# Eigenvectors from the pivots of the last search round, and the side work of an eigensolver in another order

## Chip, cores and metric

The kernel runs on the 8 cores of one Trainium2 chip. The batch of 128 graphs is split, 16 to a core, and each core solves the same small eigenproblem for itself; no core talks to another. The time is device microseconds of the slowest core.

## What is computed

`adj` is 120x120, `x` is 128x120x512. Two residual layers follow each other, each with a layer norm and a ReLU in front. The first needs the eigenvectors U of a normalised Laplacian of `adj`; the second mixes rows with two gram matrices of learned projections.

```python
Ln = dinv[:, None] * (jnp.diag(degv) - A) * dinv[None, :]
_, U = jnp.linalg.eigh(Ln)
agg = jnp.einsum('vn,bvd->bnd', U, h)            # h = relu(layernorm(x))
out = jax.nn.relu(agg @ W1 + b1) @ W2 + b2       # then an attention block gives z
x = x + jnp.einsum('nv,bvd->bnd', U, z) + z
# second layer: z_l = h W_lang', z_g = h W_grav', row-normalised causal gram matrices K,
x = x + (K @ (h @ W_V.T)) @ W_O.T
```

## The kernel before

A core works in three parts. **Part one** (to about 361 us) brings the Laplacian to tridiagonal form by 118 Householder steps and collects their product `qt`. **Part two** (to about 569 us) finds the eigenvalues and eigenvectors of the tridiagonal matrix. **Part three** runs the two layers over the 16 graphs in quads. The change lies in part two, function `eigensolver` from line 403 on, and in the helpers that `build` hands to it.

*The search on VectorE.* The tridiagonal matrix is folded: the lanes of the upper half run the pivot recurrence from the top, those of the lower half from the bottom, 60 rows each (`fold_d`, `fold_e2`). One round tries a set of shifts for each lane, 16 in round 0 and 2 x 12 in rounds 1 and 2, and fills `table[lane, row, shift]` with pivots (lines 632 to 642): per row and for each of two groups a reciprocal and a multiply-add. GpSimd writes the table's start values from row `HEAD` on (line 464). When the 59 steps are through, VectorE marks the negative pivots (`negative`, line 651), TensorE counts them over both halves (`tri_b`, line 501, and `tri_a`, line 504), and VectorE turns the counts into new lower edges (lines 658 to 680). After round 0 there is a ranking besides (lines 665 to 672). After round 2 each lane knows its eigenvalue `lamc` (line 683).

*The vectors on VectorE.* From `lamc` the kernel factorises T - lambda anew, from the top and from the bottom at once, one column at a time: 119 steps of two reciprocals (line 719) and two multiply-adds (line 722). The 13 operations of `aside` are woven in. Then the twisted factorisation picks its row (lines 729 to 758) and two refinements (`REFINE = 2`, lines 760 to 774) follow, each of four scans. `z` is complete at line 775. What follows, signs of the parts, the turn with `qt` and the scaling (lines 777 to 827), is unchanged.

*The side work.* TensorE and ScalarE use the time beside the search for work that part three needs. `PREP_OF` names five weight parts per section: products of W_lang (0) and W_grav (1), the transposed W_O (2), W_V folded into it in a high and a low part (3), small weights (4). `GRAPHS_OF` names the graphs whose first layer norm, ReLU, transposes and product with W1 are made: 0 to 2, 3 to 5, 6 to 10 beside rounds 0, 1 and 2, and 11 to 15 beside the factorisation. TensorE's queue has a round's side work ahead of that round's counts (`beside_round`). For a graph ScalarE runs the relu (line 1057), the statistics of the next graph (lines 1035 and 1037), the copy of the transposes (line 1062) and the copy of the product (line 1065); GpSimd makes mean, variance and shift between them (`pool_scale`, lines 1044 to 1052); TensorE transposes (line 1071) and multiplies (line 1077). GpSimd's queue has the table of a round ahead of the statistics of the next graphs.

Of the kernel before, what the change touches and what calls it, by code (L numbers as in the profile page):

```python
# [17 lines left out]
P = 128  # L18
# [8 lines left out]
ROUNDS = 2  # L27
REFINE = 2
# [4 lines left out]
ASIDE_FROM = 4  # L33
# [8 lines left out]
GRAPHS_OF = [range(0, 3), range(3, 6), range(6, 11), range(11, B)]  # L42
PREP_OF = [(0,), (1,), (2,), (3, 4)]
# [17 lines left out]
def eigensolver(nc, outer, ctx, adj, keep, front, prep):  # L61
# [139 lines left out]
    col_less = sb("col_less", [N, N])  # L201
    s_fixed = sem("s_search_constants")
    with ExitStack() as own:
# [96 lines left out]
        def _(dve):  # L300
# [12 lines left out]
            V.tensor_scalar(col_less[:, :], keep.col_index[0:N, 0:N], -float(N), None, ALU.add).then_inc(s_fixed, 1)  # L313
            dve.wait_ge(s_fixed, 5)
            V.tensor_copy(pair_b[:, :], pair[:, :]).then_inc(s_fixed, 1)
            V.tensor_scalar(bottom[:, :], top[:, :], -1.0, 1.0, ALU.mult, ALU.add).then_inc(s_fixed, 1)
            dve.wait_ge(s_fixed, 7)
            V.scalar_tensor_tensor(index[:, 0:1], bottom[:, :], -float(HALF_N), keep.lane[0:N, :], ALU.mult, ALU.add)\
                .then_inc(s_fixed, 1)
            dve.wait_ge(s_fixed, 8)  # L320
            V.tensor_scalar(index[:, 1:2], index[:, 0:1], float(HALF_N), None, ALU.add).then_inc(s_fixed, 1)
            V.tensor_scalar(grid_base[:, :], index[:, 0:1], float(GRID), 1.0, ALU.mult, ALU.add).then_inc(s_fixed, 1)
            dve.wait_ge(s_fixed, 10)
# [84 lines left out]
    s_tinv, s_piv = ([sem(f"s_{n}_{side}") for side in ("top", "bottom")] for n in ("pivot_inverse", "pivot"))  # L408
# [11 lines left out]
    piv = [sb(f"pivots_{side}", [N, N]) for side in ("top", "bottom")]  # L420
    pinv = [sb(f"pivot_inv_{side}", [N, N]) for side in ("top", "bottom")]
    after_zero, zero_fix = sb("after_zero", [N, N]), [sb(f"zero_fix_{side}", [N, N]) for side in ("top", "bottom")]
    dls, gam, gam_low, key = (sb(n, [N, N]) for n in ("diag_shift", "gamma", "gamma_low", "key"))
    hot, wide_coef = sb("hot", [N, N]), [sb(f"coef_{side}", [N, N + 1]) for side in ("top", "bottom")]
    coef = [wide_coef[0][:, 1:N + 1], wide_coef[1][:, 0:N]]
    coef_before, coef_after = wide_coef[0][:, 0:N], wide_coef[1][:, 1:N + 1]
    scale_d, scale_b, fwd, bwd, rhs = (sb(n, [N, N]) for n in ("scale_d", "scale_bottom", "fwd", "bwd", "rhs"))
# [4 lines left out]
    with ExitStack() as own:  # L432
# [9 lines left out]
        @block.scalar  # L442
        def _(act):
            front.act_stats(act, 0)
            for section in range(ROUNDS + 2):
                for part in PREP_OF[section]:
                    prep.act[part](act)
                for g in GRAPHS_OF[section]:
                    front.act_graph(act, g)

            act.wait_ge(s_tp, 3)
            nc.scalar.activation(zl[:, :], ps_c[0:N, 0:N], ACT.Copy).then_inc(s_zt, 1)
            act.wait_ge(s_tp, 4)
            nc.scalar.activation(z_back[:, :], ps_a[0:N, 0:N], ACT.Copy).then_inc(s_back, 1)

        @block.gpsimd
        def _(pool):
            prep.pool(pool)
            scaled = 0
            for it in range(ROUNDS + 1):  # L460
# [8 lines left out]
                until = min(GRAPHS_OF[it].stop + 1, B)  # L469
                for g in range(scaled, until):  # L470
                    front.pool_scale(pool, g)
                scaled = until
# [7 lines left out]
        def _(pe):  # L480
# [5 lines left out]
            def beside_round(section):  # L486

                for part in PREP_OF[section]:
                    prep.pe[part](pe)
                for g in GRAPHS_OF[section]:  # L490
                    front.pe_graph(pe, g)

            beside_round(0)
            for it in range(ROUNDS + 1):
# [25 lines left out]
                beside_round(it + 1)  # L520

            pe.wait_ge(s_tail, 1)
# [6 lines left out]
            pe.wait_ge(s_tail, 2)  # L529
# [5 lines left out]
        def _(dve):  # L535
# [62 lines left out]
            def beside_pairing(it):  # L598
# [5 lines left out]
                elif it == 1:  # L604
                    also(V.tensor_scalar(after_zero[:, :], noff2[:, :], PIVOT_INV_MAX, None, ALU.mult))
# [7 lines left out]
                elif it == 2:  # L613
                    also(V.reciprocal(after_zero[:, :], after_zero[:, :]))

            for it in range(ROUNDS + 1):
# [28 lines left out]
                also(V.reciprocal(qi[:, 0:wide], end))  # L647
                link(V.tensor_scalar(middle[:, 0:wide], end, top[:, 0:1], HUGE, ALU.mult, ALU.min))
# [24 lines left out]
                else:  # L673
# [5 lines left out]
                    link(V.tensor_reduce(ranks[:, :], total[:, 0:wide].rearrange("p (a k) -> p a k", a=2), AX.X, ALU.add))  # L679
# [1218 lines left out]
```

## Time and profile before

| | |
|---|---|
| median of the runs shown | 912.99 us (911.88 to 914.09) |
| the profiled execution: its time | 913.83 us |
| its span, slowest core | 911.8 us |
| the spans of the eight cores | 904.2 to 911.8 us |
| part two on the slowest core | about 361 to 569 us |

The page and all answers are of core 7, the slowest. In the timelines times count from the start of its span; an instruction's duration overlaps the start of the next one on its engine where that one does not wait for it. PE is TensorE, DVE VectorE, ACT ScalarE, POOL GpSimd. PEclk is the granted clock of TensorE as a share of 2.4 GHz.

### The profile page before, as it was taken

Reading aid. Unit: us, or ns where it says so; the run is one execution under the profiler, and the core shown is the slowest. Engines: PE = TensorE matmul, PEld = TensorE weight load, DVE = VectorE, ACT = ScalarE, POOL = GpSimd, SP = SyncE. Lnnn points to the kernel's source line nnn. Section 1 sums busy time; section 2 is a strip of 40 time slices with the busy share of each in tenths; the row PEclk is TensorE's granted clock in tenths of the full one; section 3 lists DMA queues with packets and bytes.
Section 4 is the critical chain, followed back from the end, with each engine's and each line's share of the span. In section 5 each row is a group of like instructions: output and inputs, shape, how many; then the busy total and the mean of one; then the engine's idle time right before and its main releaser. Section 6 shows DMA issues by size and latency. Waiting matters only on the chain. (4 is left out here: it accounts for less than half of the span.)

```text
span 911.8 us, 15842 instructions; the slowest of 8 cores (904.2 to 911.8 us)
## 1 busy us (share of the span) xinstructions
PE 758.7 (83%) x3886; PEld 531.6 (58%) x3886; DVE 706.2 (77%) x4874; ACT 336.8 (37%) x1057; POOL 208.0 (23%) x712
## 2 busy tenths in 40 slices
PE   0699999999999998547454856888999999999897
PEld 0576666667777776335342334445775777577575
DVE  1589999999999998989999998466367547636615
ACT  0244444444444444233350142225334433333331
POOL 0245555555444444111220011000000000000000
PEclk9869999999999999757555975798999999999999
DMA  8300000000000000012000000300000200200101
GB/s 170 96 2 1 3 2 1 2 2 2 1 3 1 2 2 2 6 41 93 0 1 0 1 0 1 87 1 1 1 0 1 87 1 1 86 1 1 42 2 44
DMA packets 11222, 18.08 MB, mean 20 GB/s; under 512 B 2441, under 2 KB 3075, under 8 KB 11131
## 3 DMA queue, kind: packets, MB, share of 16 engines
q1 hardware_dynamic: 11131, 17.07, 7.0%
q8 instruction: 32, 0.52, 0.2%
q14 instruction: 59, 0.48, 0.2%
HBM read 13.14 MB, written 3.93 MB: 19 GB/s over the span
## 5 line engine op out<-in xcount | busy, mean ns | idle before, releaser
L58 PE MATMUL hh_warm<-idle 128*128 128x256 bf16 x610 | 112.3, 286 | 20.9 <-DVE junk L308 20.9
L58 PEld LDWEIGHTS hh_warm<-idle 128*128 128x128 bf16 x610 | 52.3, 102 | 38.9 <-DVE junk L308 21.1
L641 DVE SCALAR_TENSOR_TENSOR pivot_table<-q_inv,fold_noff,pivot_table 120x12 f32<-120x12 f32 (+1 forms) x354 | 68.7, 236 | 0.0
L287 ACT ACTIVATE y_scaled<-hh_y,off_and_ab_inv 120x119 f32<-120x119 f32 (+58 forms) x118 | 36.8, 312 | 74.3 <-DVE junk_y L370 74.3
L268 PE MATMUL hh_matrix<-u_row,vn_row 1*120 1x120 f32 x236 | 56.5, 320 | 7.8 <-DVE u_row L390 4.9
L1379 POOL TENSOR_TENSOR rs<-ve,half_power 120x1 f32<-120x1 f32 x16 | 8.8, 548 | 227.6 <-DVE ve L1719 227.6
L636 DVE RECIPROCAL q_inv<-pivot_table 120x12 f32<-120x12 f32 (+1 forms) x354 | 59.6, 209 | 0.1
L279 ACT ACTIVATE hh_c_norm<-hh_c_s,half_power 120x1 f32<-120x1 f32 x118 | 34.8, 295 | 61.6 <-DVE junk L336 61.6
L252 PE MATMUL hh_y<-mat_a,hh_c_xcol 120*120 120x120 f32 x236 | 55.9, 320 | 1.2 <-POOL hh_c_xcol L223 1.2
L268 PEld LDWEIGHTS hh_matrix<-u_row,vn_row 1*120 1x120 f32 x236 | 34.3, 183 | 38.6 <-DVE u_row L390 38.6
L215 POOL TENSOR_TENSOR qt<-qt,q_add 120x120 f32<-120x120 f32 x118 | 53.0, 449 | 15.4 <-ACT q_add L297 8.8
L1077 PE MATMUL front_y<-w,front_ht 128*120 128x128 f32 x128 | 32.9, 438 | 18.6 <-ACT front_ht L1062 18.6
L252 PEld LDWEIGHTS hh_y<-mat_a,hh_c_xcol 120*120 120x120 f32 x236 | 34.9, 187 | 19.1 <-ACT mat_a L293 10.7
L264 PE MATMUL hh_matrix<-mat_a,ident 120*120 120x120 f32 x236 | 45.4, 275 | 0.0
L269 PE MATMUL hh_matrix<-vn_row,u_row 1*120 1x120 f32 x236 | 44.8, 270 | 0.0
L1077 PEld LDWEIGHTS front_y<-w,front_ht 128*120 128x120 f32 x128 | 27.9, 315 | 24.3 <-ACT front_ht L1062 24.3
L297 ACT ACTIVATE q_add<-hh_r,hh_c_vcn 120x120 f32<-120x120 f32 x118 | 42.0, 356 | 0.2
L293 ACT ACTIVATE mat_a<-hh_matrix 120x118 f32<-120x118 f32 (+58 forms) x118 | 26.0, 220 | 41.6 <-PE hh_matrix L269 41.6
L1583 ACT ACTIVATE prob<-bank,nmax 128x256 f32<-128x256 f32 x64 | 29.5, 473 | 27.5 <-DVE nmax L1691 27.5
L221 POOL TENSOR_TENSOR hh_c_alpha<-row_even,nudges 120x1 f32<-120x1 f32 x59 | 21.9, 372 | 63.8 <-DVE row_even L387 35.5
L1615 ACT ACTIVATE z_t<-bank 128x480 f32<-128x480 f32 x32 | 18.0, 576 | 48.7 <-PE bank L1499 24.1
L1188 PE MATMUL w_t<-wo_full_t,raw 128*128 128x512 f32 x64 | 31.5, 638 | 4.8 <-ACT wvo_hi L1212 2.7
(459 smaller groups left out, 2207.1 us busy)
## 6 DMA issues: line engine op xcount, KB each, us to landing
front_x<-in_x SPq DMA_DIRECT2D x1, 3840.0 KB, 24.0
x<-in_x SPq DMA_DIRECT2D x16, 240.0 KB, 4.2
out<-x SPq DMA_DIRECT2D x16, 240.0 KB, 2.8
raw<-in_L_gnn_W_lang SPq DMA_DIRECT2D x1, 1024.0 KB, 7.4
raw<-in_L_gnn_W_grav SPq DMA_DIRECT2D x1, 1024.0 KB, 5.3
raw<-in_L_gnn_W_O SPq DMA_DIRECT2D x1, 1024.0 KB, 5.4
raw<-in_L_gnn_W_V SPq DMA_DIRECT2D x1, 1024.0 KB, 7.9
w<-in_L_gnn_W SPq DMA_DIRECT2D x2, 256.0 KB, 24.4
```

Source lines behind the costliest of these rows:

```text
L58: nc.tensor.matmul(bank[:, 0:WARM_COLUMNS], idle[:, 0:P], idle[:, 0:WARM_COLUMNS], start=True, stop=True)
L215: G.tensor_tensor(qt[:, :], qt[:, :], q_add[:, :], ALU.subtract).then_inc(hh["qt"], 1)
L252: nc.tensor.matmul(ps_y[0:N, 0:N], c["xcol"][:, 0:1].to_broadcast([N, N]), mat[:, 0:N], start=True, stop=True).then_inc(hh["y"], 1)
L264: nc.tensor.matmul(ps_m[0:N, 0:N], ident[0:N, 0:N], mat[:, 0:N], start=True, stop=False)
L268: nc.tensor.matmul(ps_m[0:N, 0:N], vn_row[:, :], u_row[:, 0:N], start=False, stop=False)
L269: nc.tensor.matmul(ps_m[0:N, 0:N], u_row[:, :], vn_row[:, 0:N], start=False, stop=True).then_inc(hh["upd"], 1)
L279: A(c["norm"][:, :], c["s2"][:, :], ACT.Sqrt, bias=keep.half_power[0:N, 4:5]).then_inc(hh["norm"], 1)
L287: A(ys[:, rest], ps_y[0:N, rest], ACT.Copy, scale=pair_inv[:, 0:1]).then_inc(hh["ys"], 1)
L297: A(q_add[:, :], ps_r[0:N, 0:N], ACT.Copy, scale=c["vcn"][:, 0:1]).then_inc(hh["qm"], 1)
L636: V.reciprocal(qinv[g][:, 0:per], table[:, i - 1, part[g]]).then_inc(s_inv[g], 1)
L641: V.scalar_tensor_tensor(table[:, i, part[g]], qinv[g][:, 0:per], fold_e2[:, i - 1:i], table[:, i, part[g]], ALU.mult, ALU.add).then_inc(s ...
L1077: last = nc.tensor.matmul(front.yb[0:N, 0:HID], htf[:, c, :], w1[:, c, :], start=(c == 0), stop=(c == DC - 1))
```

## The change

1. The last round's table already holds pivots of T - shift for shifts next to the eigenvalue. VectorE chooses, for each lane and half, the shift just below the eigenvalue (`chosen`, `pick`), takes its 60 pivots out of the table (`picked`, `kept`), and TensorE brings the two halves to the lane of their eigenvalue with four products against half-identities (`unfold`, made by ScalarE at the start of part two).
2. The factorisation, the choice of the twisted row and the two refinements go. In their place stand one reciprocal of all pivots, a 2x2 system for the middle pair and five solves (`SOLVES = 5`), each of an inward scan, a scaling, the middle pair and an outward scan.
3. All 16 graphs and all weight parts now lie beside the three rounds (`SIDE_OF`); nothing is left beside the vectors.
4. Within a graph ScalarE does the relu of the next graph and the statistics of the one after it between the two copies, and TensorE the next graph's transposes behind the products.
5. The high product of a value weight stays in its bank and the low part is added to it, where before the high product was computed twice.

```diff
-GRAPHS_OF = [range(0, 3), range(3, 6), range(6, 11), range(11, B)]
-PREP_OF = [(0,), (1,), (2,), (3, 4)]
+SIDE_OF = [[("weight", 0)] + [("graph", g) for g in range(0, 6)],
+           [("weight", 1)] + [("graph", g) for g in range(6, 12)],
+           [("weight", 2), ("weight", 3), ("weight", 4)] + [("graph", g) for g in range(12, B)]]
+SCALED_BY = [7, 13, B]
...
@@ scalar
-            front.act_stats(act, 0)
+            for side in range(2):
+                rows = slice(side * HALF_N, (side + 1) * HALF_N)
+                for a in range(2):
+                    mine, other = (slice(k * HALF_N, (k + 1) * HALF_N) for k in (a, 1 - a))
+                    nc.scalar.activation(unfold[side][a][:, mine], ident[0:N, rows], ACT.Copy)
+                    nc.scalar.activation(unfold[side][a][:, other], ident[0:N, rows], ACT.Copy, scale=0.0).then_inc(s_unfold, 1)
+            front.act_begin(act)
@@ tensor
+            front.pe_begin(pe)
             beside_round(0)
...
+                    pe.wait_ge(s_unfold, 4)
+                    pe.wait_ge(s_kept, 1)
+                    for side in range(2):
+                        for a in range(2):
+                            last = nc.tensor.matmul(ps_c[0:N, side * HALF_N:(side + 1) * HALF_N], unfold[side][a][:, :],
+                                                    kept[:, a, :], start=(side == 0 and a == 0), stop=(a == 1),
+                                                    skip_group_check=True)
+                    last.then_inc(s_natural, 1)
+                else:
+                    beside_round(it + 1)
@@ vector, after the last round's counts
+                    if it == ROUNDS:
+                        also(V.tensor_scalar(chosen[:, :], ranks[:, :], 1.0, None, ALU.max))
...
+            for a in range(2):
+                also(V.tensor_scalar(pick[:, a, :], steps_row[:, :], chosen[:, a:a + 1], -0.5, ALU.is_equal, ALU.add))
+            link(V.scalar_tensor_tensor(picked[:, :, :],
+                                        pick[:, :, :].rearrange("p a s -> p (a s)").unsqueeze(1).to_broadcast([N, HALF_N, WIDEST]),
+                                        2.0 * HUGE, table[:, :, :], ALU.mult, ALU.min))
+            V.tensor_reduce(kept[:, :, :].rearrange("p a i -> p i a"), picked[:, :, :].rearrange("p i (a s) -> p i a s", a=2),
+                            AX.X, ALU.max).then_inc(s_kept, 1)
...
-            for i in range(1, N):
-                    V.reciprocal(pinv[k][:, before[k]:before[k] + 1], piv[k][:, before[k]:before[k] + 1]).then_inc(s_tinv[k], 1)
-                    V.scalar_tensor_tensor(piv[k][:, here[k]:here[k] + 1], pinv[k][:, before[k]:before[k] + 1],
-                                           noff2[:, noff_at[k]:noff_at[k] + 1], piv[k][:, here[k]:here[k] + 1],
-                                           ALU.mult, ALU.add).then_inc(s_piv[k], 1)
...
-            for turn in range(REFINE):
...
+            dve.wait_ge(s_natural, 1)
+            also(V.scalar_tensor_tensor(zero_fix[:, :], ps_c[0:N, 0:N], -HUGE, after_zero[:, :], ALU.is_le, ALU.mult))
+            link(V.reciprocal(pinv[:, :], ps_c[0:N, 0:N]))
+            link(V.scalar_tensor_tensor(pinv[:, :], pinv[:, :], PIVOT_INV_MAX, zero_fix[:, :], ALU.min, ALU.add))
+            link(V.tensor_tensor(coef, noff_in[:, :], pinv[:, :], ALU.mult))
...
+            for turn in range(SOLVES):
+                if last_turn:
+                    also(V.tensor_reduce(size, outward[:, :], AX.X, ALU.max, apply_absolute_value=True))
+                if turn:
+                    also(V.tensor_tensor_scan(inward[:, :], coef_before, outward[:, :], 0.0, ALU.mult, ALU.add))
+                if last_turn:
+                    also(V.reciprocal(size, size))
+                link(V.scalar_tensor_tensor(inward[:, :], inward[:, :], size if last_turn else GROWTH, pinv[:, :],
+                                            ALU.mult, ALU.mult))
+                link(V.tensor_tensor(joint[:, :], inward[:, swapped], pair_coef, ALU.mult))
+                link(V.scalar_tensor_tensor(inward[:, near], inward[:, near], grown, joint[:, :], ALU.mult, ALU.add))
+                link(V.tensor_tensor_scan(outward[:, ::-1], coef[:, ::-1], inward[:, ::-1], 0.0, ALU.mult, ALU.add))
@@ one graph on ScalarE
+            def act_begin(act):
+                act_stats(act, 0)
+                act_relu(act, 0)
+                act_stats(act, 1)
             def act_graph(act, g):
-                act.wait_ge(fr["shift"], g + 1)
-                nc.scalar.activation(hf[:, :], xf[:, g, :], ACT.Relu, bias=fcol("shift", g),
-                                     scale=fcol("rstd", g)).then_inc(fr["h"], 1)
-                if g + 1 < B:
-                    act_stats(act, g + 1)
                 act.wait_ge(fr["t"], g + 1)
                 nc.scalar.activation(htf[:, :, :], ...).then_inc(fr["ht"], 1)
+                if g + 1 < B:
+                    act_relu(act, g + 1)
+                if g + 2 < B:
+                    act_stats(act, g + 2)
                 act.wait_ge(fr["y"], g + 1)
@@ one graph on TensorE
             def pe_graph(pe, g):
                 pe.wait_ge(fr["ht"], g + 1)
                 for c in range(DC):
                     last = nc.tensor.matmul(front.yb[0:N, 0:HID], htf[:, c, :], w1[:, c, :], start=(c == 0), stop=(c == DC - 1))
                 last.then_inc(fr["y"], 1)
+                if g + 1 < B:
+                    pe_begin(pe, g + 1)
@@ value weights on TensorE
+                for part, c in PASSES:
+                    bank_ = prep.bank[c % 2]
+                    if part == "high":
+                        pe.wait_ge(s_wv, before + PASS_OF["low", c - 2] if c >= 2 else before)
+                        for r in range(DC):
+                            last = nc.tensor.matmul(bank_[:, :], raw2[:, r, c * P:(c + 1) * P], wo_full[:, r, :],
+                                                    start=(r == 0), stop=(r == DC - 1))
+                    else:
+                        pe.wait_ge(s_wv, before + PASS_OF["high", c])
+                        last = nc.tensor.matmul(bank_[:, :], minus[:, :], wvo[0][:, c, :], start=False, stop=True,
+                                                skip_group_check=True)
```

## Rows read from the trace of the kernel before

**Rows 1.** The page's first line: span, instructions and the spans of the eight cores.

```profile
span 911.8 us, 15842 instructions; the slowest of 8 cores (904.2 to 911.8 us)
```

**Rows 2.** Stretches: two search rounds, then factorisation with refinement; columns in first line.

```profile
core 7: us, PE busy (x) PEld busy (x) DVE busy (x) ACT busy (x) POOL busy (x), PEclk, DMA share, GB/s
...
411.90:448.10 36.20, 20.27 (x71) 14.03 (x70) 36.06 (x243) 12.12 (x35) 6.38 (x16) 0.69 0.18 59
...
452.30:488.50 36.20, 16.21 (x67) 12.66 (x65) 36.06 (x243) 15.48 (x37) 9.13 (x26) 0.55 0.00 1
...
492.60:560.90 68.30, 49.17 (x136) 26.19 (x136) 67.50 (x538) 19.95 (x45) 5.44 (x20) 0.77 0.00 1
```

**Rows 3.** Timeline, TensorE: weight part, products, counts, value weights; idle in brackets.

```profile
371.82 5.46 PE L1157 MATMUL w_t<-raw 128*128 128x128 f32 x16 [9.60 <-issue]
...
401.01 2.06 PE L1077 MATMUL front_y<-w,front_ht 128*120 128x128 f32 x8 [1.12 <-ACT front_ht L1062]
...
402.87 1.01 PE L501 MATMUL tri_b<-negative_pivots,pair_bf 120*120 120x480 bf16 x2
...
448.11 1.46 PE L501 MATMUL tri_b<-negative_pivots,pair_bf 120*120 120x480 bf16 x3 [6.55 <-DVE negative_pivots L651]
...
488.48 1.46 PE L501 MATMUL tri_b<-negative_pivots,pair_bf 120*120 120x480 bf16 x3 [8.30 <-DVE negative_pivots L651]
...
499.80 3.70 PE L1188 MATMUL w_t<-wo_full_t,raw 128*128 128x512 f32 x8 [0.69 <-ACT wvo_hi L1212]
```

**Rows 4.** Groups by line, VectorE: busy us, mean ns of one, idle before.

```profile
L722 DVE SCALAR_TENSOR_TENSOR pivots_bottom<-pivot_inv_bottom,noff_row,pivots_bottom 120x1 f32<-120x1 f32 x119 | 25.5, 214 | 0.0
```

**Rows 5.** Timeline, VectorE, last round's counts to z: start us, us, line, operation.

```profile
490.21 0.18 DVE L658 TENSOR_SCALAR total<-tri_a 120x24 f32<-120x24 f32 x1 [0.68 <-PE tri_a L504]
...
492.09 0.27 DVE L682 TENSOR_SCALAR scal<-low_edge,bottom_half,widths 120x1 f32<-120x1 f32 x1
...
492.65 0.28 DVE L710 TENSOR_SCALAR pivots_top<-diag_row,eigenvalue 120x120 f32<-120x120 f32 x1
...
560.56 0.28 DVE L775 TENSOR_TENSOR z<-z,z_low 120x120 f32<-120x120 f32 x1
```

**Rows 6.** Groups by line and form, VectorE, 362 to 570 us.

```profile
L665 DVE TENSOR_TENSOR below_it<-total,col_index 120x1920 f32<-120x1920 f32 x1 | 2.2, 2159 | 0.0
...
L667 DVE TENSOR_REDUCE rank<-below_it 120x120 f32<-120x1920 f32 x1 | 2.2, 2153 | 0.0
...
L614 DVE RECIPROCAL after_zero<-after_zero 120x120 f32<-120x120 f32 x1 | 0.9, 896 | 0.0
...
L761 DVE TENSOR_TENSOR_SCAN fwd<-coef_top,rhs 120x120 f32<-120x120 f32 x2 | 0.8, 407 | 0.1
...
L766 DVE TENSOR_TENSOR fwd<-fwd,bwd 120x120 f32<-120x120 f32 x2 | 0.6, 283 | 0.1
```

**Rows 7.** Timeline, ScalarE, 360 to 590 us.

```profile
370.51 0.72 ACT L1037 ACTIVATE front_squares<-front_x,front_minus 120x512 f32<-120x512 f32 x1 [7.93 <-POOL front_minus L1044]
...
387.35 0.81 ACT L1057 ACTIVATE front_h<-front_x,front_shift,front_rstd 120x512 f32<-120x512 f32 x1
...
392.67 0.80 ACT L1057 ACTIVATE front_h<-front_x,front_shift,front_rstd 120x512 f32<-120x512 f32 x1
...
425.95 0.81 ACT L1057 ACTIVATE front_h<-front_x,front_shift,front_rstd 120x512 f32<-120x512 f32 x1
...
453.84 0.80 ACT L1057 ACTIVATE front_h<-front_x,front_shift,front_rstd 120x512 f32<-120x512 f32 x1
...
532.25 1.28 ACT L1246 ACT_TABLE_LOAD   x1
...
533.74 0.80 ACT L1057 ACTIVATE front_h<-front_x,front_shift,front_rstd 120x512 f32<-120x512 f32 x1
```

**Rows 8.** Timeline, GpSimd, the second graph's statistics.

```profile
394.16 0.19 POOL L1044 TENSOR_TENSOR front_minus<-front_sum,half_power 120x1 f32<-120x1 f32 x1 [2.84 <-ACT front_squares L1035]
...
396.44 0.19 POOL L1052 TENSOR_TENSOR front_shift<-front_minus,front_rstd 120x1 f32<-120x1 f32 x1
```

More of the change, by code:

```diff
@@ L27 @@
 ROUNDS = 2
-REFINE = 2
+SOLVES = 5
+GROWTH = 2.0 ** 12
 WIDEST = max(GRID, 2 * SHIFTS)
@@ L443, in _ @@
         def _(act):
-            front.act_stats(act, 0)
[L445 to L449, printed above, removed]
+            for side in range(2):
[5 more added lines that the diff above has]
+            front.act_begin(act)
+            for section in SIDE_OF:
+                for kind, k in section:
+                    if kind == "weight":
+                        prep.act[k](act)
+                    else:
+                        front.act_graph(act, k)
             act.wait_ge(s_tp, 3)
@@ L486, in beside_round @@
             def beside_round(section):
[L488 to L491, printed above, removed]
+                for kind, k in SIDE_OF[section]:
+                    if kind == "weight":
+                        prep.pe[k](pe)
+                    else:
+                        front.pe_graph(pe, k)
+            front.pe_begin(pe)
             beside_round(0)
@@ L775, in _ @@
-            V.tensor_tensor(z[:, :], z[:, :], zl[:, :], ALU.add).then_inc(s_tail, 1)
-            dve.wait_ge(s_tail, 1)
+            also(V.tensor_scalar(cut[:, tops, 0:CUTS], cut[:, tops, 0:CUTS], lamc[:, 0:1], None, ALU.subtract))
+            link(from_middle())
+            also(V.reciprocal(cut[:, tops, 0:CUTS], cut[:, tops, 0:CUTS]))
+            link(V.tensor_tensor(ends, ends, ends, ALU.mult))
+            also(V.tensor_tensor(cut[:, tops, 0:CUTS], cut[:, tops, 0:CUTS], cut[:, 4:6, 0:CUTS], ALU.mult))
@@ L1072, in pe_graph @@
                 last.then_inc(fr["t"], 1)
+            def pe_graph(pe, g):
                 pe.wait_ge(fr["ht"], g + 1)
@@ L1236, in take_value_weights @@
             def take_value_weights(act):
-                for c in range(DC):
-                    for part in wvo:
-                        take(act, part[:, c, :], P, D)
+                for part, c in PASSES:
+                    act.wait_ge(s_wpe, taken[0] + 1)
+                    nc.scalar.activation(wvo[0 if part == "high" else 1][:, c, :], prep.bank[c % 2][:, :], ACT.Copy)\
+                        .then_inc(s_wv, 1)
+                    taken[0] += 1
             def take_small(act):
```

165 lines of the change are left out of this document (61 added, 104 removed).

## The prediction, made before the change was run

> **What bounds the kernel now.** I read the page first, then the stretches of the solver, then the timelines of the four engines inside it. The page's first line [rows 1] gives the profiled execution's span, 911.8 us; its time was 913.83, so 2.0 us lie around the span. The median of the runs shown is 912.99, 0.84 lower than that execution. I make the sum against 913.83 and take 0.84 off at the end.
>
> The solver's middle part is VectorE's. In search rounds 1 and 2 VectorE is busy 36.06 of 36.20 us, and in the stretch of the factorisation and refinement 67.50 of 68.30 us [rows 2]. TensorE is busy 16 to 20 us of each of those two rounds: its products for the counts wait 6.55 and 8.30 us for VectorE's signs [rows 3]. So here a VectorE instruction taken away is time taken away, and side work on TensorE, ScalarE and GpSimd costs nothing until TensorE comes late to the counts of a round. In round 0 it already does not wait: the counts start the moment the third graph's products have gone in [rows 3].
>
> **What goes.** The factorisation is two chains of 119 steps; 119 of its multiply-adds on one of two sides stand in [rows 4], 214 ns each. I take the whole path instead of single instructions: from the first look at the last round's counts (490.21) to the end of z (560.56 + 0.28) are 70.6 us [rows 5]. All that the change puts in their place lies between the same two points.
>
> **What comes.** From 490.21 to the eigenvalue's first operation, 492.09, nothing changes: 1.9 us, plus one small operation for `chosen`. The two small operations up to the eigenvalue took 0.56 together [rows 5], so 0.28 each when they wait on each other.
> - `pick`, two operations of 12 columns: 0.55.
> - `picked`, 120x1440 with one operand broadcast, and `kept`, a maximum over it. No row has them. The nearest are a 120x1920 operation with broadcast operands, 2159 ns, and a reduction of 1920 columns, 2153 ns [rows 6]; by columns 1.62 us each, 3.2 together. Above, they take the 1920-column price, 4.3; below, half of the scaled one, 1.6. I take 3.2, since the kind of operation is the same.
> - the eigenvalue: 0.56.
> - TensorE: two one-column products and four products of 60 columns that turn `kept` round. Eight instructions of 128 columns took 2.06 us [rows 3]. The four lesser ones before are four instructions, 1.0; the four new products are eight instructions, 1.0 (half the columns) to 2.06, I take 1.7. Together 2.7, in which VectorE does the seven cut operations (under 2 us by 0.28 each), so these are hidden; without that cover they cost those 2 us.
> - the pivots' inverse: a 120x120 reciprocal took 896 ns, a 120x120 operation 283, with about 0.03 until a dependent one [rows 6]. One reciprocal 0.93, three operations of 0.31, seven small ones at 0.25: 3.6.
> - five solves: two scans of 407 ns [rows 6], one 120-column operation and two small ones, 0.44 + 0.31 + 0.25 + 0.25 + 0.44 = 1.69, five times 8.45; the first scan lies under small operations (-0.44), the last solve's scaling adds 0.5: 8.5. Between 0.20 and 0.28 per small operation the solves move by 0.5 us either way.
> - two copies into z: 0.4.
>
> Sum: 1.9 + 0.55 + 3.2 + 0.56 + 2.7 + 3.6 + 8.5 + 0.4 = 21.4; with `chosen` 21.5. Against 70.6 this saves **49.1 us**, between 46.5 and 52 with the bounds above. The copies and memsets added beside rounds 1 and 2 lie under the wait for TensorE; the one copy ahead of the last round's signs costs 0.1.
>
> **What the side work then costs.** Before, five graphs and the last two weight parts lay beside the factorisation, which gave them 68.3 us [rows 2]. Now all 16 graphs must be done before the last round's counts, six, six and four beside rounds 0, 1 and 2. So I follow that chain.
>
> *One graph.* Before, ScalarE began one relu 387.35, the next 392.67: 5.32 us, since the transposes waited for the relu and the relu for the products [rows 7]. In the new order the relu of graph g+1 is followed at once by the statistics of g+2. From a relu's start (392.67) the sum goes to GpSimd's minus (394.16), then to the square, and GpSimd's shift ends at 396.44 + 0.19 [rows 7, 8]; with 0.07 for the next start this is **4.03 us**. The next relu needs that shift, so this is the new step. ScalarE's two copies fit into its 1.4 us wait for the shift, and TensorE's 2.06 for the products and half that for four transposes make 3.1 of 4.03.
>
> *Round 0.* ScalarE now does the relu of graph 0 and the statistics of graph 1 before it makes the negative identities for the first weight part. From the end of one square to the end of the next is one step, so that part starts 4.0 later than 371.82 [rows 3]. It took 15.5 until ScalarE was free at 387.35; now it is free at 391.4. The relu of graph 1 goes at 391.9, that of graph 6 five steps later, 412.05. The products of graph 5 start 0.75 before it (two copies after the square), the transposes of graph 6 follow, 1.0, and the counts go in 1.86 + 1.0 after the products' start (401.01 to 402.87 before [rows 3]): 414.15. That is **11.3 us late**, and VectorE has nothing queued but the wait.
>
> *Round 1.* The second weight part hangs on round 0's ranks, so ScalarE is free from it at 425.95 + 11.3 [rows 7]; relu 7 goes 0.5 later at 437.75, relu 12 at 457.9, the counts at 460.0. VectorE's signs are there at 448.11 + 11.3 = 459.4. Late by 0.6; in all 11.9.
>
> *Round 2.* The output weight's transposes leave ScalarE free at 453.84 + 11.9 = 465.75 [rows 7]. The value weights now make four high passes instead of eight, 3.70 each [rows 3], four low products of about 0.9 and two waits of 0.7 for ScalarE: 19.8. The small transposes and the exponentials with their table load (532.25 to 533.74 [rows 7], and about 1.5 before) add 3.0. Relu 13 goes at 489.05, relu 15 at 497.1; the transposes, copy and products of graph 15 come after it, and the counts at 501.7. VectorE: 488.48 + 11.9 + 0.1 = 500.5. Late by 1.2; in all **13.2**, the added copy included.
>
> ScalarE's eight half-identity copies at the start lie under its 7.93 us wait for GpSimd [rows 7]; without it they would cost under 2.5 us. The main stage behind z has the same instructions.
>
> Sum: 913.83 - 49.1 + 13.2 = 877.9 in an execution like the profiled one, and **877.1 us** at the median.
>
> **A rule against it.** GpSimd's small operations for a graph now run more densely inside the rounds. In round 2 before, with five graphs, GpSimd was busy 9.13 us, in round 1, with three, 6.38; VectorE's time was 36.20 in both [rows 2]. So I charge nothing for them. The Trainium skill, "SBUF — State Buffer", section "SBUF: two separate sides", says that VectorE and GpSimd share a port pair as an exclusive lock, and that the loser blocks for the whole instruction. By it three more graphs in rounds 0 and 1 (by the two rounds' 2.75 us for two graphs, 1.4 us of GpSimd each) would add 4.1 us to each round; round 0 hides it behind TensorE's lateness, and some 3 us would stay: 881. For small operations the two rounds speak against it.
>
> **Rivals.**
> - *TensorE is hardly late.* If the denser side work brings TensorE to its full clock (granted 0.69 and 0.55 in the two rounds [rows 2]), the last products and transposes of a round take half, 1.5 us less. If the step were also TensorE's own 3.1, round 0 would be 5 x 0.93 + 1.5 = 6.2 less late, 5.1, and the later rounds not at all: 870.0, median **869.1**; with no lateness at all 864.0. Against it: the step hangs on GpSimd's chain and not on TensorE. 0.20 for a time between 862 and 871.
> - *The step stays at 5.32*, because a wait that I take as hidden stays. Then round 0 is 17.7 late, round 1 7.1, round 2 3.8, in all 28.7: 893.4, median **892.6**. The old order's waits are gone from the code, so 0.18 for 885 to 895.
> - *Slower.* ScalarE alternates Copy, Relu, Copy and Square in each graph. A table load took 1.28 us [rows 7]; if each change of function needed one, four per graph, 13 steps on the path would be 5.1 longer: 67 us, 944. It would take away the whole gain from 35.9 / 13 = 2.8 us per step on. Against it: the same functions alternate before without a load, and the load stands only ahead of the exponential [rows 7]. 0.02.
> - *Within 2%.* Step 5.32 and the wide selections, solves and turning at their upper bounds: 892.6 + 2.6, just over the line. 0.05.
> - My forecast, 872 to 884: 0.55.
>
> **How the numbers follow.** The forecast is 877.1. Its own bounds are 872 to 884. For eight in ten I reach into both side cases, down to no lateness and up to a step near 5.3: 864 to 891. About 2%, 18 us, is what a measurement here can tell from no change, so faster means under 894.7: 0.93; within 2%: 0.05; slower: 0.02.
>
> **What would show it.** From the last look at the counts to z: 21.5 us. VectorE's waits for the counts: some 11 us more in round 0, about 1 more in the others. Relu to relu: 4.03 us, ended by GpSimd's shift. `picked` and `kept` at 1.6 us each. A step of 5.3, a table load inside a graph, or waits of VectorE inside the solves would make it wrong.

## The result and the profile after

The changed kernel took 882.8 us at the median (874.2 to 889.0) against 914.3 us of the kernel before beside it: a ratio of 0.964, 95% interval [0.960, 0.967]. A second series gave 874.8 us and 0.960 [0.956, 0.965]. The profiled execution took 875.63 us; the forecast was 877.9 for an execution like the profiled one and 877.1 for the median. In nine of the twelve listed executions of the first series two or more neighbouring cores needed some 10 us more than the others, at a lower granted clock, which is why that median lies above the profiled execution; below, single times are of executions without such a pair where nothing else is said (the ratios take in both), and the changed kernel's own number is then 874.3 us, the median of six in both series.

```profile
span 873.8 us, 15329 instructions; the slowest of 8 cores (866.2 to 873.8 us)
```

The span was 911.8 us [rows 1]. The next fence is the view of stretches, as [rows 2]: the two search rounds, and from the last look at the counts to z.

```profile
core 1: us, PE busy (x) PEld busy (x) DVE busy (x) ACT busy (x) POOL busy (x), PEclk, DMA share, GB/s
426.60:462.80 36.20, 26.77 (x109) 20.35 (x108) 36.03 (x255) 20.40 (x55) 8.50 (x28) 0.69 0.18 59
467.00:503.00 36.00, 27.43 (x87) 16.53 (x85) 35.75 (x245) 14.80 (x33) 3.61 (x11) 0.77 0.00 0
503.40:524.10 20.70, 2.65 (x12) 2.47 (x12) 17.49 (x61) 0.00 (x0) 0.00 (x0) 0.50 0.00 1
```

VectorE is as full in the rounds as before, 36.03 of 36.20 us, with 8.50 us of GpSimd beside it instead of 6.38. The third stretch was 68.3 us of factorisation and refinement [rows 2]; now 20.7 us hold everything. VectorE's timeline, to set beside [rows 5] (start, duration, line, operation, idle time in brackets):

```profile
417.61 0.17 DVE L690 TENSOR_SCALAR total<-tri_a 120x16 f32<-120x16 f32 x1 [13.05 <-PE tri_a L516]
...
462.93 0.18 DVE L690 TENSOR_SCALAR total<-tri_a 120x24 f32<-120x24 f32 x1
...
503.41 0.18 DVE L690 TENSOR_SCALAR total<-tri_a 120x24 f32<-120x24 f32 x1 [0.52 <-PE tri_a L516]
...
505.75 1.66 DVE L719 SCALAR_TENSOR_TENSOR picked<-pick,pivot_table 120x1440 f32<-120x1440 f32 x1
507.44 1.66 DVE L722 TENSOR_REDUCE kept_pivots<-picked 120x120 f32<-120x1440 f32 x1
...
512.28 0.28 DVE L751 SCALAR_TENSOR_TENSOR zero_fix<-tri_c,after_zero 120x120 f32<-120x120 f32 x1 [0.71 <-PE tri_c L536]
...
515.65 0.28 DVE L776 SCALAR_TENSOR_TENSOR inward<-inward,pivot_inv 120x120 f32<-120x120 f32 x1
...
517.30 0.28 DVE L776 SCALAR_TENSOR_TENSOR inward<-inward,pivot_inv 120x120 f32<-120x120 f32 x1
...
523.89 0.19 DVE L782 COPY z<-outward 120x60 f32<-120x60 f32 x1
```

From the look at the last counts (503.41) to the end of z (523.89 + 0.19) are 20.67 us, where 70.63 were [rows 5]. In that path VectorE waits only 0.78 and 0.71 us for TensorE. The first line is the price: 13.05 us of waiting for round 0's counts. At 462.93 there is no wait, at 503.41 one of 0.52.

TensorE's timeline, to set beside [rows 3]:

```profile
364.24 0.34 PE L492 MATMUL tri_a<-mat_a,ident 120*120 120x1 f32 x2 [0.90 <-PEq L205]
...
416.34 1.01 PE L513 MATMUL tri_b<-negative_pivots,pair_bf 120*120 120x480 bf16 x2
...
461.58 1.19 PE L513 MATMUL tri_b<-negative_pivots,pair_bf 120*120 120x480 bf16 x3
...
501.68 1.45 PE L513 MATMUL tri_b<-negative_pivots,pair_bf 120*120 120x480 bf16 x3 [1.27 <-DVE negative_pivots L683]
...
524.13 0.46 PE L544 MATMUL tri_c<-ident,z 120*120 120x120 f32 x1 [11.89 <-DVE z L782]
```

The counts of round 0 go in at 416.34, with no idle time in brackets: TensorE came late to them. In round 2 it is TensorE that waits, 1.27 us at 501.68. It then idles 11.89 us before z. ScalarE's timeline, as [rows 7]:

```profile
406.45 0.82 ACT L1064 ACTIVATE front_h<-front_x,front_shift,front_rstd 120x512 f32<-120x512 f32 x1 [0.84 <-POOL front_shift L1059]
...
410.46 0.82 ACT L1064 ACTIVATE front_h<-front_x,front_shift,front_rstd 120x512 f32<-120x512 f32 x1 [0.84 <-POOL front_shift L1059]
...
485.53 1.28 ACT L1274 ACT_TABLE_LOAD   x1
...
487.48 0.81 ACT L1064 ACTIVATE front_h<-front_x,front_shift,front_rstd 120x512 f32<-120x512 f32 x1
```

From relu to relu are 4.01 us, ended by GpSimd's shift; before it was 5.32 [rows 7]. The only table load in the side work stands ahead of the exponentials.

Put together on this core: part two begins 2.36 us later than before (tri_a's first product at 364.24 against 361.88), the last look 13.20 later (503.41 against 490.21 [rows 5]). The lateness is 10.84 us. So 913.83 - 49.96 (vectors) + 10.84 = 874.7; the remaining 0.9 is that later start, 2.36, less 1.24 behind z and 0.2 around the span.

### The profile page after: what moved, and what is told of

It is laid out like the page before. It is cut to its first block and busy times, and to the rows that moved or that the text cites. A ratio compares the mean times of both kernels' runs of the same rounds, so it can differ in the third digit from the quotient of the medians.

```text
span 873.8 us, 15329 instructions; the slowest of 8 cores (866.2 to 873.8 us)
## 1 busy us (share of the span) xinstructions
PE 735.1 (84%) x3862; PEld 523.3 (60%) x3862; DVE 654.1 (75%) x4398; ACT 338.7 (39%) x1065; POOL 207.9 (24%) x712
## 5 line engine op out<-in xcount | busy, mean ns | idle before, releaser
L1097 PE MATMUL front_y<-w,front_ht 128*120 128x128 f32 x128 | 31.1, 419 | 19.6 <-ACT front_ht L1075 19.6
L254 PEld LDWEIGHTS hh_y<-mat_a,hh_c_xcol 120*120 120x120 f32 x236 | 34.9, 187 | 19.2 <-ACT mat_a L295 10.7
L266 PEld LDWEIGHTS hh_matrix<-mat_a,ident 120*120 120x120 f32 x236 | 35.3, 191 | 0.0
```

What stands on the lines that cost most here:

```text
L254: nc.tensor.matmul(ps_y[0:N, 0:N], c["xcol"][:, 0:1].to_broadcast([N, N]), mat[:, 0:N], start=True, stop=True).then_inc(hh["y"], 1)
L266: nc.tensor.matmul(ps_m[0:N, 0:N], ident[0:N, 0:N], mat[:, 0:N], start=True, stop=False)
L1097: last = nc.tensor.matmul(front.yb[0:N, 0:HID], htf[:, c, :], w1[:, c, :], start=(c == 0), stop=(c == DC - 1))
```

## Experiments

**The changed kernel again.**

> The changed kernel once more, with nothing altered, as the baseline of this series and because its times scatter more (874 to 889 us) than its profiled execution (875.6 us) explains. Theory A (the path is what the trace of the changed kernel shows): the profiled stretches repeat, counts of the last round to z in 20.7 us, part two's start to the first look of round 0 in 53.4 us. Theory B (the scatter is the granted clock of pairs of cores): in executions of 881 us or more two neighbouring cores show about 880 us and a lower granted clock while the other six stay at 865 to 872 us, and the extra time of the two lies in the main stage (342 us long), not in the search or the vectors. Rival: the extra time lies in the solver, beside the denser side work.

Measured: 873.5, 873.6 and 875.9 us, and 880.6 with a pair. The stretches of theory A come again: 20.67 us from the counts to z and 53.4 to the first look, with 13.0 us of waiting. The profiled execution had no pair, so theory B had to wait for another run (last section).

**One part undone: the order within a graph.** Only the order on ScalarE and TensorE goes back (shortened, in words):

```diff
 def act_graph(act, g):
+    act.wait_ge(fr["shift"], g + 1); relu(g)
+    act_stats(act, g + 1)
     copy of the transposes
-    act_relu(act, g + 1)
-    act_stats(act, g + 2)
     copy of the product
```

> The changed kernel with one part undone: within a graph the order of the kernel before (one row at a time through ScalarE, no begun-ahead transposes), the same sections. Theory A (the step of a graph is set by the chain between GpSimd's shift, ScalarE and TensorE, which the new order shortens from 5.32 to 4.03 us): steps of about 5.3 us again, 7 x 1.3 = 9 us more lateness in round 0 and some 4 to 6 us more in round 1, so 10 to 15 us slower than the changed kernel. Rival (the step is set by how much ScalarE and TensorE have to do, and the order hardly counts): steps of 4.0 to 4.3 us and a time within 3 us of the changed kernel.

(A section has six graphs; the expectation counted seven.) Measured: 893.9 us, ratio 0.980 [0.977, 0.982], so 19.6 us slower than the changed kernel. ScalarE's timeline and VectorE's waits (total, times, longest) of that kernel:

```profile
397.29 0.81 ACT L1063 ACTIVATE front_h<-front_x,front_shift,front_rstd 120x512 f32<-120x512 f32 x1
...
402.60 0.81 ACT L1063 ACTIVATE front_h<-front_x,front_shift,front_rstd 120x512 f32<-120x512 f32 x1
```

```profile
DVE total L689 <- PE tri_a L515: 32.4, 3, 16.7
```

The step is 5.31 us, and the waits for the counts grow from 13.5 to 32.4 us. The rival falls: the order inside a graph is worth almost 20 us here, more than I expected, because rounds 1 and 2 have no slack left to take a longer step (their waits are 9.2 and 6.5 us).

**One part alone: the vectors.** The new vectors, with all side work left as and where it was, its order within a graph and the high product made twice included (shortened, in words, against the changed kernel):

```diff
-SIDE_OF = 6 / 6 / 4 graphs and all weights beside the rounds
+SIDE_OF = 3 / 3 / 5 graphs, weights 0 to 2 beside the rounds;
+          weights 3, 4 and 5 graphs behind the kept products
```

> The kernel before with only the vectors exchanged: pivots of the last round and five solves, while side work keeps the order, the products and the sections of before (last five graphs and weights 3 and 4 still beside the vectors). Theory A (the vectors' 70.6 us hid the last section of side work, so that z's transposes now wait for TensorE behind it): z is ready about 49 us earlier, but its transposes start no more than 5 to 10 us earlier than before; 905 to 914 us. Rival (the side work of that section gets by beside what follows, and the shorter vector path counts alone): 914 - 49 = 865 us.

Measured: 907.5 us, ratio 0.995 [0.993, 0.997]. VectorE and TensorE:

```profile
509.32 0.19 DVE L781 COPY z<-outward 120x60 f32<-120x60 f32 x1
...
537.86 0.15 DVE L1283 TENSOR_SCALAR gate<-gate 128x1 f32<-128x1 f32 x1 [23.02 <-ACT gate L1253]
...
558.15 0.16 DVE L828 SCALAR_TENSOR_TENSOR scal<-cuts,scal 120x1 f32<-120x1 f32 x1 [19.17 <-POOL scal L488]
```

```profile
561.46 2.06 PE L1083 MATMUL front_y<-w,front_ht 128*120 128x128 f32 x8 [0.66 <-ACT front_ht L1068]
563.32 0.41 PE L543 MATMUL tri_c<-ident,z 120*120 120x120 f32 x1
...
568.82 1.12 PE L1423 MATMUL bank<-w,hid 128*120 128x512 f32 x2 [0.45 <-ACT hid L1579]
```

In the kernel before the transpose of z stood here:

```profile
560.90 0.46 PE L523 MATMUL tri_c<-ident,z 120*120 120x120 f32 x1 [1.27 <-DVE z L775]
```

z is ready at 509.5, but its transpose goes in at 563.32, right behind the fifth graph's products. VectorE meanwhile waits 23.0 us for the exponentials, which stand behind the value weights in ScalarE's queue, and 19.2 us for a GpSimd operation that stands behind the last graph's statistics in GpSimd's. Of some 50 us saved, none arrives at z's transposes: on the eight cores they start 201.6 to 202.9 us after part two's start, before it was 197.9 to 199.1. Theory A holds. The 5 us that the kernel gains arise behind them: from z's transposes to the end are 341.9 to 342.3 us, before 349.1 to 350.9. By then VectorE has most of the signs done, TensorE's pauses behind z are 0.36 and 0.43 us (core 7 of the kernel before: up to 1.11 and 1.57), and its granted clock is at the upper level when the main stage starts (1.00 from 568 us on; L1423 takes 1.12 us, the same products 2.06 in the kernel before).

**The other part alone: the side work**, beside the old factorisation.

```diff
-GRAPHS_OF, PREP_OF of before (3 / 3 / 5 / 5 graphs)
+SIDE_OF, act_begin, pe_begin, PASSES of the changed kernel; vectors of before
```

> The kernel before with only the side work exchanged: all 16 graphs and all five weight parts beside the three rounds in the new order, the value weight's high product once; the vectors by the old factorisation, beside which nothing is left to do. Theory A (the lateness is the side work's alone, and the old vectors neither hide nor add any): round 0's counts come 11 us later and nothing is won back, 922 to 925 us against 912.4 of the kernel before. Rival (the vectors' part gains from having no side work beside it, through the clock or shared memory): 905 to 913 us.

Measured: 923.5 to 924.6 us (ratio 1.015 [1.011, 1.019]): 11 us slower than before, as theory A has it. VectorE's waits, 3.3 us in all in the kernel before:

```profile
DVE total L663 <- PE tri_a L508: 13.9, 3, 12.0
```

So one part alone brings 5 us, the other costs 11, and both together bring 38: the first makes the time, the second lets it through.

**One part undone: the value weight's high product once.**

```diff
-for part, c in PASSES: high product once, low part added on top
+for c in range(DC): for low in range(2): high product each time
```

> The changed kernel with one part undone: the folded value weight's high product is computed a second time for its low part, as in the kernel before (eight passes over the weight instead of four, 3.70 us each), in the order of the changed kernel's sections. Theory A (round 2's side work stands within 1.3 us of the search, so every microsecond added there comes through): 4 x 3.7 = 14.8 us more TensorE work beside round 2, less TensorE's wait of 1.3 us for the signs, so 12 to 14 us slower than the changed kernel, 886 to 889 us, and a new wait of VectorE of 12 to 14 us for the counts of round 2. Rival (TensorE has room in round 2, as it has in the kernel with the side work spread): within 3 us of the changed kernel.

Measured: 889.4 us in the one execution without a pair, 15.1 more than the changed kernel and a little more than the 12 to 14 expected (ratio 0.982 [0.977, 0.987]). VectorE's waits from 480 us on, on a core outside the pair:

```profile
DVE total L690 <- PE tri_a L516: 16.3, 1, 16.3
```

The wait was 0.5. Each pass costs not 3.70, as expected, but 4.39, with a wait of 0.69 for ScalarE's copy: 4 x 4.39 - 1.27 = 16.3. Round 2 has indeed no room beyond that 1.27.

**Where the lateness comes from: the side work spread.** The same work, dealt out to where TensorE had room:

```diff
 SIDE_OF = [
-  [w0, graphs 0-5], [w1, graphs 6-11], [w2, w3, w4, graphs 12-15]]
+  [w0, graphs 0-2], [graph 3],          # [graph 3]: between round 0's counts and the ranks
+  [w1, graphs 4-9], [w2, w3, w4, graphs 10-13],
+  [graphs 14-15]]                       # behind the kept products
-SCALED_BY = [7, 13, B]
+SCALED_BY = [5, 11, B]
```

> The changed kernel with its side work dealt out otherwise: three graphs instead of seven beside round 0, one between the counts of round 0 and the ranking products, six instead of six with weight 1 beside round 1, four with weights 2 to 4 beside round 2, and the last two graphs behind the kept products, beside the solves. Theory A (almost all of the lateness of 10.8 us arises in round 0, because TensorE reaches tri_a's matmuls 13.0 us late; the side work is a sum that the three rounds and the solves can hide): the wait for tri_a in round 0 falls from 13.0 us to 2 us or less, and the kernel gets 6 to 10 us faster than the changed kernel, 864 to 870 us for its undisturbed executions. Rival (the work is as long wherever it stands, so the lateness only moves to rounds 1 and 2 and to z's transposes): within 2 us of the changed kernel.

Measured: 863.5 us, ratio 0.949 [0.943, 0.955]. VectorE's waits for the counts, and TensorE:

```profile
DVE total L691 <- PE tri_a L518: 2.3, 3, 1.0
```

```profile
501.05 2.06 PE L1098 MATMUL front_y<-w,front_ht 128*120 128x128 f32 x8 [0.66 <-ACT front_ht L1076]
509.66 0.45 PE L545 MATMUL tri_c<-ident,z 120*120 120x120 f32 x1 [6.55 <-DVE z L783]
```

All three waits together are 2.3 us. From part two's start to the last look are 127.9 us on this core (361.1 to 489.0), against 128.3 before: no lateness is left. The last two graphs are through at about 503, and TensorE still idles 6.55 us before z. The lateness was a matter of place, and all of it goes without any work being left out. This version beats both kernels.

> The kernel with the side work spread once more, as the neighbour of the run with products before z: 861 to 865 us in undisturbed executions, looks of rounds 1 and 2 45.7 and 86.7 us after that of round 0. If two neighbouring cores are about 10 us longer in the profiled execution, theory B of the first run (granted clock of these two, and then only in the first part of the main stage) says that their clock there is 0.81 where the others have 1.00.

The second series gave 862.9 and 864.2 us, ratio 0.947 [0.944, 0.950]; the median of five such executions in both series is 863.0 us. The looks of rounds 1 and 2 came 46.2 and 86.7 us after that of round 0. The profiled execution had no pair.

**Is the new path the path?** The spread kernel with fewer solves:

```diff
-SOLVES = 5
+SOLVES = 3
```

> The kernel with the side work spread, with three solves instead of five (fewer steps of the iteration, so the vectors are less accurate). Theory A (the path from the counts of the last round to z is VectorE's alone, and z's transposes wait for it): two solves of 1.65 us less, 3.3 us faster than the spread kernel, about 860 us, of which some may be lost to the two graphs whose side work lies beside the solves. Rival (TensorE and ScalarE with those two graphs set the start of z's transposes): within 1 us of the spread kernel's 863.5.

Measured: 859.1, 859.1 and 859.5 us, ratio 0.946 [0.939, 0.952]. TensorE at z:

```profile
506.66 0.46 PE L545 MATMUL tri_c<-ident,z 120*120 120x120 f32 x1 [4.17 <-DVE z L783]
```

That is 3.9 us below the spread kernel's 863.0, whose executions scatter by 2: two solves of 1.65 come through in full. TensorE still waits 3.2 to 4.3 us for z on every core, so VectorE alone sets the start of z's transposes there.

**Does GpSimd hold VectorE?** First small operations, four for each graph:

```diff
+for k in range(4):
+    T(spare[:, 4*g+k:4*g+k+1], const[0:N, 5:6], const[0:N, 6:7], ALU.mult)
```

> The kernel with the side work spread, and four more small GpSimd operations for every graph that nobody reads or waits for (one column each, about 0.21 us, so 0.85 us a graph and 13.6 us in all, nearly all while VectorE is busy with the search). Theory A (small GpSimd operations do not hold VectorE): VectorE's stretches between the looks stay at 45.7 and 41.0 us, and the time within 2 us of the spread kernel's 863.5. Rival (VectorE and GpSimd shut each other out for whole instructions, as the Trainium skill, SBUF — State Buffer, section SBUF: two separate sides, has it): GpSimd's added time comes out of VectorE's, some 5 us in round 1 with six graphs and 10 to 13 us in all, 873 to 877 us.

Measured: 862.6, 863.5 and 864.7 us (ratio 0.949 [0.944, 0.954]), no difference. The added group, and the stretches between the looks in this kernel and in the spread one:

```profile
L1063 POOL TENSOR_TENSOR front_spare<-half_power 120x1 f32<-120x1 f32 x64 | 12.8, 236 | 0.0
```

```profile
398.60:444.90 46.30, 35.35 (x134) 28.20 (x135) 43.86 (x269) 23.24 (x63) 19.03 (x66) 0.61 0.13 47
444.90:485.40 40.50, 31.69 (x108) 19.75 (x107) 39.60 (x258) 20.71 (x47) 10.28 (x38) 0.79 0.00 1
```

```profile
402.30:448.00 45.70, 31.92 (x133) 24.87 (x134) 43.79 (x268) 22.93 (x62) 13.43 (x35) 0.69 0.14 47
448.00:489.00 41.00, 32.29 (x108) 20.35 (x107) 39.64 (x258) 20.92 (x47) 7.95 (x22) 0.79 0.00 1
```

GpSimd is busy 29.3 instead of 21.4 us, and the two stretches are 86.8 against 86.7 us. Then wide ones:

```diff
 nc.gpsimd.tensor_tensor(table[...])            # 120x1248
+if it:
+    nc.gpsimd.tensor_tensor(spare[it - 1], rows, rows, ALU.subtract)   # 120x1248, nobody reads it
```

> The kernel with the side work spread, and behind GpSimd's table operation of rounds 1 and 2 a second one of the same size (120x1248, two operands, about 2.4 us) that writes a buffer nobody reads. VectorE waits for no result of it. Theory A (a wide GpSimd operation with two operands holds VectorE, as the one pair of VectorE operations of 2.02 instead of 0.37 us beside the table operation suggests): a second such pair in each of the two rounds, 1.6 us longer each, 3.3 us slower than the spread kernel, about 867 us. Rival (that pair is long for another reason, the table's own rows): no further long pair, within 1 us of the spread kernel's 863.5.

Measured: 866.8 us, ratio 0.951 [0.947, 0.954], 3.8 us slower than the spread kernel. GpSimd and VectorE of this kernel, then VectorE at the same place in the spread kernel:

```profile
411.35 2.46 POOL L478 TENSOR_TENSOR pivot_table<-fold_diag,shifts 120x1248 f32<-120x1248 f32 x1 [2.32 <-DVE shifts L661]
413.78 2.26 POOL L484 TENSOR_TENSOR spare<-fold_diag 120x1248 f32<-120x1248 f32 x1
```

```profile
411.96 4.10 DVE L676 SCALAR_TENSOR_TENSOR pivot_table<-q_inv,fold_noff,pivot_table 120x12 f32<-120x12 f32 x2
```

```profile
410.73 2.02 DVE L672 SCALAR_TENSOR_TENSOR pivot_table<-q_inv,fold_noff,pivot_table 120x12 f32<-120x12 f32 x2
...
412.93 0.37 DVE L672 SCALAR_TENSOR_TENSOR pivot_table<-q_inv,fold_noff,pivot_table 120x12 f32<-120x12 f32 x2
```

The pair of VectorE operations that lies beside GpSimd's wide operations takes 4.10 instead of 2.02 us, and 0.37 elsewhere; VectorE waits for nothing of the second one. No second long pair comes, as theory A had it; the first one lasts until the second GpSimd operation is through. The added 2.26 us on GpSimd became 2.08 us on VectorE.

**TensorE kept at work before z.**

```diff
+warm_products(nc, keep.idle, ps_a, 24)
 pe.wait_ge(s_tail, 2)
```

> The kernel with the side work spread, and 24 products of 256 columns that nobody reads put into TensorE's wait of 6.5 us before z's transposes (about 0.228 us each at the lower clock, 5.5 us). Theory A (the lower granted clock, 0.50, at the start of the main stage follows TensorE's idle time before z): z's transposes and the first products of the main stage run at 1.00, L1446 in 1.02 instead of 2.06 us, and the kernel is 2 to 4 us faster than the spread kernel. Rival (the pauses of TensorE behind z, 1.1 and 1.6 us, keep the clock at 0.50 whatever ran before): within 1 us of the spread kernel.

Measured: 864.6 and 865.9 us at the lowest, ratio 0.949 [0.946, 0.952]: nothing won. In the profiled execution, on the six cores outside its pair, z's transposes to the end are 348.3 to 350.8 us, in the spread kernel 348.8 to 351.2. TensorE of core 3, then its stretches (granted clock third from the right):

```profile
501.84 2.78 PE L63 MATMUL tri_a<-idle 128*128 128x256 bf16 x24
509.49 0.46 PE L546 MATMUL tri_c<-ident,z 120*120 120x120 f32 x1 [4.87 <-DVE z L784]
...
519.60 2.06 PE L1447 MATMUL bank<-w,hid 128*120 128x512 f32 x2 [0.45 <-ACT hid L1603]
```

```profile
502.00:508.00 6.00, 2.62 (x25) 2.11 (x22) 5.41 (x20) 0.28 (x1) 0.00 (x0) 0.95 0.00 0
508.00:515.00 7.00, 3.96 (x15) 2.31 (x15) 6.13 (x45) 0.54 (x2) 0.58 (x1) 0.50 0.00 0
```

The clock rises to its upper level (0.95) during the added products, and z's transposes and the first products of the main stage are at 0.50 again, L1447 at 2.06 us. On this core the products were through in 2.78 us instead of the 5.5 expected, so a pause of 4.87 us was left before z, and it alone doesn't decide between the theories. Core 2 does: there the pause before z was 2.85 us and z's transposes still ran at the upper level (1.00 from 506.8 to 508.6 us, the first in 0.32 us), but behind the next pause, 1.54 us, the twelve products took 2.74 us, as in the spread kernel, and L1447 took 2.06 too. So the rival holds as far as this run goes: the pauses behind z bring the clock down again whatever ran before. With the vectors alone, where these pauses were 0.36 and 0.43 us, the main stage did start at the upper level.

## Why the prediction was right, and where it was off

- *What bounds the kernel* held. A VectorE instruction taken away was time taken away (three solves), and side work cost nothing until TensorE came late (the side work spread).
- *What comes, 21.5 us*: 20.67. Term by term, as VectorE's timeline has them: to `pick` 1.94 (1.9 and `chosen`), `pick` 0.40 (0.55), `picked` and `kept` 3.26 (3.2), the eigenvalue 0.52 (0.56), TensorE with the cut operations beside it 2.75 (2.7), the pivots' inverse 3.37 (3.6), the solves 8.13 (8.5), the copies 0.30 (0.4). The small operations were a little dear throughout; no term is off by more than 0.4.
- *One graph, 4.03 us*: 4.01 to 4.15, ended by the shift. Undoing it gave 5.31 and 893.9 us; the rival "the step stays at 5.32" had put that case at 892.6.
- *Round 0, 11.3 us late*: 11.1. The mechanism too: undoing the crowding of round 0 removed it.
- *Round 1, 0.6 more*: 0.4 less, VectorE waits for nothing at 462.93.
- *Round 2, "Late by 1.2; in all 13.2"* is the step that failed. TensorE is there 1.27 us before the signs; in all it was 10.84. Relu 13, worked out for 489.05, went at 487.48 - 2.36 = 485.1, 3.9 us earlier: 2.2 by the end of the output weight's transposes (1.2 of it round 1's smaller lateness), 1.0 in the value weights (18.8 for 19.8), the rest in the small ones. The granted clock of that round was 0.77 instead of 0.55 [rows 2]; that this is the reason was not tried.
- The two misses, 0.8 and 2.4 us, went the same way; the part outside the solver gave 0.9 back. Hence 875.6 for 877.9.
- *"The main stage behind z has the same instructions"*: true, but it is mostly there that a pair of cores may lose some 10 us. The prediction had no term for it, and at the median it is larger than each of the misses above: 882.8 us in the first series, 5.7 above the forecast, though both misses lie on the other side.
- *The rivals.* "TensorE is hardly late" fell as a statement about this kernel, 10.84 us, though the spread version, at 863.0, shows that its 864.0 is what the same instructions can do. No table load came into the graphs.
- *The rule weighed against it.* More small GpSimd operations cost VectorE nothing (86.8 against 86.7 us), so charging nothing was right. The Trainium skill, "SBUF — State Buffer", section "SBUF: two separate sides", has a GpSimd operation and a VectorE operation with two inputs in SBUF exclude each other for the whole instruction. For VectorE the runs show it with the wide operations alone, 2.08 us lost beside 2.26; to the small ones it lost nothing.

## What to carry to other kernels

When a change shortens the path under which side work is hidden, price both halves apart: here the short path alone brought 5 us, none of it ahead of z's transposes, the moved work alone cost 11, both together brought 38. Then deal the side work out by the slack of each stretch and not in equal parts: round 0 had room for three graphs and not six, and moving the rest was worth the 11 us that were left. A longer step in a crowded stretch is paid once per repeat: 1.3 us in a graph's order were almost 20.

## What the hardware showed that was not expected

*Two neighbouring cores at a lower clock, in the first part of the main stage and in round 2.* The run with more small GpSimd operations was profiled in such an execution (cores 4 and 5 at 869.9 and 869.8 us, the others 852.7 to 861.6). Its cores 4 and 6 in one stretch of the main stage, 528 to 552 us (the granted clock stands third from the right):

```profile
core 4: us, PE busy (x) PEld busy (x) DVE busy (x) ACT busy (x) POOL busy (x), PEclk, DMA share, GB/s
528.00:552.00 24.00, 21.42 (x71) 12.62 (x70) 13.75 (x31) 7.35 (x24) 0.55 (x1) 0.81 0.00 0
...
core 6: us, PE busy (x) PEld busy (x) DVE busy (x) ACT busy (x) POOL busy (x), PEclk, DMA share, GB/s
528.00:552.00 24.00, 20.91 (x82) 12.59 (x82) 16.20 (x38) 9.33 (x29) 1.10 (x2) 1.00 0.00 1
```

Core 4, and core 5 like it, has 0.81, between the two levels of 1.2 GHz (0.50) and 2.4 GHz (1.00), core 6 has 1.00. In the profiled execution with the high product twice cores 6 and 7 have 0.81 (556 to 570 us), and cores 4 and 5 have 1.00. From z's transposes to the end the pair takes 362.1 and 362.5 us in the first of these executions and 359.3 and 356.7 in the second, the other cores 349.0 to 351.3. So theory B of the first run holds for most of the extra time. It does not hold before z. In round 2 of the second execution TensorE's products for the value weights are at the lower clock on the pair too (0.81 from 480 to 500 us, 0.89 to 1.00 on the others), and VectorE waits longer for the counts behind them. Core 6, TensorE and VectorE:

```profile
472.97 4.49 PE L1210 MATMUL w_t<-wo_full_t,raw 128*128 128x512 f32 x8 [0.69 <-ACT wvo_hi L1234]
```

```profile
516.70 0.18 DVE L690 TENSOR_SCALAR total<-tri_a 120x24 f32<-120x24 f32 x1 [22.48 <-PE tri_a L516]
```

Eight such products take 3.70 us on the other cores, and the wait there is 16.1 to 16.9. In the run with more small GpSimd operations the same wait is 2.8 us on the pair and at most 1.1 on the others. So the rival (extra time in the solver, beside the denser side work) has a part of some 2 and 6 us in these two. Among the 28 executions of the kernel before that ran beside these series no pair is some 10 us longer (one is, by some 20), so the changed and the spread kernels meet it more often; why was not tried. The Trainium skill, "TensorE: Matmul & The Clock Gate", section "Part 1: The HAM clock gate (the "warmup" mystery)", tells of a current limit that takes a whole die to 13/16, or 0.81, when three of its cores run dense matmuls. The level agrees with these rows, the reach does not: here it is two neighbouring cores, and the other two of their die run at 1.00 in the same stretch. What puts a pair into this state is open and was not tried.

*Wide against small GpSimd operations* (above): a 120x1248 operation holds a two-operand VectorE operation almost for its whole length, while 64 more operations of one column are free. The other way round a small one can wait: in the spread kernel a one-column GpSimd operation that began beside VectorE's 120x1920 operation with two inputs took 1.79 us, until that one was through, where such operations take 0.19. The table operation, made once a round, is a wide one, and so it already costs this kernel 2.02 - 0.37 = 1.65 us in each of rounds 1 and 2; whether it can be placed better was not tried.
